# The edge attributes' product as two 64-row tiles of TensorE in a graph layer

**Profile.** The page is one execution under the profiler, slowest core; times in us unless marked ns, Lnnn a source line. Parts: engine busy times, 40 slices in busy tenths (PEclk is TensorE's granted clock), DMA queues, the critical chain, the costliest instruction groups (busy, mean ns, idle before and its releaser), DMA issues.

```text
span 792.8 us, 15433 instructions
## 1 busy us (share of the span) xinstructions
PE 760.4 (96%) x4340; PEld 551.9 (70%) x4340; DVE 679.9 (86%) x2585; ACT 662.5 (84%) x1483; POOL 572.1 (72%) x599
## 2 busy tenths in 40 slices
PE   2899999999999999999999999999999999999992
PEld 1577777677767777776777776777677677767771
DVE  6889899889889988988998998898899889889951
ACT  4778888888988888898888888898888888988880
POOL 6767777777777777777777777777777777777432
PEclk9999999999999999999999999999999999999997
DMA  6547666665666676666566666657666665765521
GB/s 188 191 165 243 221 188 227 228 212 193 238 232 194 236 235 206 205 231 232 193 246 236 198 220 235 225 191 246 235 197 232 235 216 198 238 237 194 180 102 55
DMA packets 75262, 166.00 MB, mean 209 GB/s; under 512 B 39405, under 2 KB 46853, under 8 KB 62765
## 3 DMA queue, kind: packets, MB, share of 16 engines
q1 hardware_dynamic: 54924, 128.53, 46.4%
q0 software_dynamic: 18816, 36.12, 14.6%
q10 hardware_dynamic: 1440, 0.40, 0.3%
HBM read 90.59 MB, written 76.86 MB: 211 GB/s over the span
## 4 chain that ended last, share of the span: by engine, by line
PE 94%; DVE 2%; ACT 1%; DMA 1%; issue 1%; POOL 0%; ACTq 0%; POOLq 0%; DVEq 0%
PE bO L960 22%; PE bP L947 22%; PE bT L938 17%; PE bE L960 5%; PE bP L997 5%; PE bM L1016 5%; PE bP L1000 5%; PE bM L1014 5%; PE bO L954 3%; PE bM L938 1%; PE bE L954 1%; PE bM L1012 1%; DMA b<-in_L_gnn_msg_b_dram 1%; DVE st L699 1%; POOL out_dram L506 0%
## 5 line engine op out<-in xcount | busy, mean ns | idle before, releaser
L506 POOL DMA_INDIRECT out_dram<-xd,row_idx x192 | 191.4, 997 | 82.5 <-issue 58.8
L501 POOL DMA_INDIRECT xs<-in_x_dram,in_idx x188 | 182.5, 970 | 57.3 <-issue 57.0
L501 POOL DMA_INDIRECT xd<-in_x_dram,in_idx x188 | 177.6, 945 | 57.3 <-issue 52.4
L960 PEld LDWEIGHTS bO<-U,uT 128*128 128x128 f32 x1568 | 195.2, 192 | 31.1 <-issue 23.7
L960 PE MATMUL bO<-U,uT 128*128 128x128 f32 x1568 | 209.1, 276 | 0.0
L947 PE MATMUL bP<-hT,U1a 128*128 128x512 f32 x392 | 205.2, 605 | 2.6 <-ACT hT L556 2.6
L619 ACT ACTIVATE uT<-bP,c 128x512 f32<-128x512 f32 x196 | 133.8, 683 | 54.9 <-PE bP L947 54.9
L852 DVE TENSOR_TENSOR xin<-bO,xin 128x512 f32<-128x512 f32 x196 | 134.2, 685 | 33.6 <-PE bO L960 33.6
L561 ACT ACTIVATE y<-xin,shift,rstd 128x128 f32<-128x128 f32 x344 | 159.9, 494 | 0.0
L699 DVE BATCH_NORM_STATS2 st<-xin 128x6 f32<-128x128 f32 x784 | 155.9, 276 | 2.6 <-DMA xin<-in_x_dram 2.6
L769 DVE TENSOR_SCALAR y<-xin,mean,rstd 128x128 f32<-128x128 f32 x440 | 128.9, 360 | 5.1
(11 more groups left out here) (109 smaller groups left out, 922.4 us busy)
## 6 DMA issues: line engine op xcount, KB each, us to landing
xin<-in_x_dram SPq DMA_DIRECT2D x49, 1024.0 KB
out_dram<-xin SPq DMA_DIRECT2D x48, 1024.0 KB, 4.3
erow_dram<-xd SPq DMA_DIRECT2D x48, 256.0 KB
ea<-in_edge_attr_dram SPq DMA_DIRECT2D x49, 128.0 KB
mask<-mask_dram SPq DMA_DIRECT2D x49, 128.0 KB, 3.2
out_dram<-xd,row_idx POOLq DMA_INDIRECT x192
xs<-in_x_dram,in_idx POOLq DMA_INDIRECT x188
xd<-in_x_dram,in_idx POOLq DMA_INDIRECT x188
```

What stands on the lines that cost most here:

```text
L501: pool.indirect_dma_start(t[:, c, :], None, x, bass.IndirectOffsetOnAxis(in_idx[:, g, n, c:c + 1], 0)).then_inc(s_src[g % R], 16)
L506: pool.indirect_dma_start(out, bass.IndirectOffsetOnAxis(table[:, g, c:c + 1], 0), xd[g % R][:, c, :], None, bounds_check=NODES - 1, oob_i ...
L960: last = mm(bank[:, c * D:(c + 1) * D], u[:, c, :], U2[:, :], start=False, stop=c == 3, skip_group_check=seeded)
```

**Timings so far.**

| | before |
|---|---|
| median of three runs (lowest to highest) | 795.48 us (794.22 to 796.3) |
| the profiled execution's own time | 794.61 us |
| its span in the profile | 792.8 us |
| TensorE matmuls busy (PE) | 760.4 us, 96% of the span |
| TensorE weight loads busy (PEld, beside the matmuls) | 551.9 us, 70% |
| VectorE busy (DVE) | 679.9 us, 86% |
| ScalarE busy (ACT) | 662.5 us, 84% |
| GpSimd busy (POOL) | 572.1 us, 72% |
| share of TensorE in the chain that ended last | 94% |
| granted TensorE clock | 0.99 of full speed |

**Computes.**

```python
def _L0_gnn_ref(x, edge_index, edge_attr, msg_w1, msg_b1, msg_w2, msg_b2, upd_w1, upd_b1, upd_w2, upd_b2):
    row, col = (edge_index[0], edge_index[1])
    m_in = jnp.concatenate([x[row], edge_attr], axis=1)      # 25000 x (128 + 64)
    h = jax.nn.relu(m_in @ msg_w1 + msg_b1)                  # msg_w1: 192 x 128
    messages = h @ msg_w2 + msg_b2
    aggregated = jax.ops.segment_sum(messages, col, num_segments=x.shape[0])
    u_in = jnp.concatenate([x, aggregated], axis=1)
    u = jax.nn.relu(u_in @ upd_w1 + upd_b1)
    updated_x = u @ upd_w2 + upd_b2
    return updated_x
edge_index = jnp.stack([src, dst])
h = jnp.maximum(_layernorm(x, axis=-1), 0.0)                 # x: 100000 x 128
return x + _L0_gnn_ref(h, edge_index, edge_attr_64, ...)
```

**Patch.** The two products of the edge attributes take only the 64 partitions in which their weights are not zero. They write 256 columns each, one into `bP[1]` and one into `bE`. The product of `W1a` runs as two products of 256 columns, one into each bank, reading every other block of 128 columns of `hsT`. ScalarE evicts the two banks with two activations of 256 columns each into every other block of `zT`. TensorE also waits, ahead of these products, until the edge output of the group before has left `bE`.

```diff
+        def every_other(t, h):
+            return t[:, :].rearrange("d (j h p) -> d j h p", j=2, h=2)[:, :, h, :]
...
                 act.wait_ge(p_z, g + 1)
-                nc.scalar.activation(zT[:, :], bP[1][:, :], ACT.Relu, bias=b1[:, 0:1]).then_inc(a_z, 1)
+                for h, bank in enumerate((bP[1], bE)):
+                    last = nc.scalar.activation(every_other(zT, h), bank[:, 0:2 * P].rearrange("d (j p) -> d j p", j=2),
+                                                ACT.Relu, bias=b1[:, 0:1])
+                last.then_inc(a_z, 1)
                 evac_u(g, 1)
...
                 pe.wait_ge(a_ea, g + 1)
                 wait(pe, a_z, g)
+                if g == 0:
+                    pe.wait_ge(s_starts, 1)
+                wait(pe, v_oute, g)
+                banks = (bP[1], bE)
                 for h in range(2):
-                    mm(bP[1][:, :].rearrange("d (j h p) -> d j h p", j=2, h=2)[:, :, h, :], W1b[h][:, :],
-                       eaT[:, :].rearrange("d (j p) -> d j p", j=2), start=h == 0, stop=False)
+                    mm(banks[h][:, 0:2 * P], W1b[h][h * DE:h * DE + DE, :], eaT[h * DE:h * DE + DE, :], start=True, stop=False)
                 pe.wait_ge(a_hs, g + 1)
-                mm(bP[1][:, :], W1a[:, :], hsT[:, :], start=False, stop=True).then_inc(p_z, 1)
+                for h in range(2):
+                    last = mm(banks[h][:, 0:2 * P].rearrange("d (j p) -> d j p", j=2), W1a[:, :], every_other(hsT, h),
+                              start=False, stop=True)
+                last.then_inc(p_z, 1)
```

**Outcome.** Change in run time: -0.24%.

| | before | after |
|---|---|---|
| median of 20 runs each (lowest to highest) | 794.46 us (792.66 to 796.57) | 792.95 us (790.92 to 794.36) |
| ratio after / before, 95% interval | | 0.9976 (0.9966 to 0.9985) |
| span in the profile | 792.8 us | 789.3 us |
| TensorE matmuls busy | 760.4 us | 757.1 us |
| ScalarE busy | 662.5 us | 669.2 us |

The change is worth 0.24%, 1.9 us (1.2 to 2.7), by the ratio over all runs; the medians lie 1.5 us apart. The spans differ by more, 3.5 us, but the two profiled executions also had clocks 0.4% apart, so the spans are not used to size the change. The executions of the kernel after took 790.9 to 791.6 us at granted clocks of 0.993 and 0.994, and 794.2 to 794.4 us at 0.988, so a single pair of executions would not show a change of this size.

A forecast was written before the change was run, and what follows sets the result against it. TensorE was taken to bound the kernel; 795.5 us less 10.7 for overlap plus 6.2 for changes of tile size gave 791.0 us. The range was 780 to 804 us, 8 times in 10.

The forecast's parts named there:

- What bounds the kernel: TensorE, busy 96% of the span and 94% of the chain that ended last; a change in product spacing reaches the end.
- The term for the overlap: Attributes' products: only the first tile's second record runs beside the second tile's first; 0.22 us a group, 10.7 us less.
- Full overlap: Attributes' products: both tiles overlap fully, 21.3 us less; with the same changes of tile size, 780.4 us.
- The term for the changes of tile size: TensorE between 128-row and 64-row products, twice a group: each shows a third of a load, 0.06 us; 6.2 us more.
- the way to a slower kernel: Each change of tile shows a whole load, 0.38 us a group or 18.6 us: 803.4 us; slower had chance 0.35.
- The sum: Whole kernel: 795.5 - 10.7 + 6.2 = 791.0 us.
- The best chance: Whole kernel's time: 0.47 for faster, against 0.18 for within 0.3% and 0.35 for slower.
- W1a in two halves adds nothing: W1a's product on TensorE: splitting keeps its columns, and loads were hidden behind 256 columns already; nothing added.
- ScalarE's second eviction stays hidden: ScalarE: two evictions near 372 ns for one of 690, some 0.05 us a group, hidden because zT's reader comes later.
- The wait until `bE` is free costs nothing: TensorE ahead of the attributes' products: bE was read out by 410.83 and is wanted at 412.99, so no cost.

**Why the prediction was right in its direction, and wrong in both terms.**

**Main cause.** The change makes the kernel 1.9 us faster (ratio 0.9976, 0.9966 to 0.9985) because two effects of some 20 us nearly cancel. Streaming two 64-row tiles side by side saves 0.43 us in each of 49 groups, 21 us: with both products put on the same 64 rows, so that only the overlap was gone (this leaves out half of the attributes), the time was 814.49 us against 792.95. Changing TensorE's tile size twice a group loses 0.2 us each time, 0.39 us a group, 19 us: that same run, which keeps the changes and has no overlap, is 2.45% slower than the kernel before (19.5 us), and with four changes a group and no overlap the loss was 38.5 us, once 14.3 us of a wait that this run brought with it are taken off. With the attributes put back over 128 rows and all the rest of the change kept, the time was that of before (ratio 1.0005).

**What bounds the kernel** (TensorE, whose products follow each other without a gap there, so that their spacing reaches the end): right. In each run the median change of the spacing, times 49, gave the timed difference within 2 us, from 2 us to 53.

**The term for the overlap** (of the four matmul records of the attributes' two products only one is hidden, since both records of the first tile come before those of the second; 10.7 us less): mis-sized by half. The records started in pairs, at 410.51 and 410.52 and at 410.83 and 410.84 us in the timeline, so that two of four were hidden, 21 us less. Full overlap had been named as another way, at 21.3 us, and it is what came. The step that failed is the assumed order of a product's two records: they do not keep together when the next product sits on other rows. The Trainium skill, "TensorE: Matmul & The Clock Gate", Part 3 on packing small matmuls, says that matmuls on different row groups start about 4 ns apart; the trace agrees as far as its 0.01 us can show it.

**The term for the changes of tile size** (a third of a 190 ns load each, 6.2 us more): measured three times as large. It measured 0.20 us a change, 19 us in all, just above the whole load of 0.19 us that had been taken for the most that a change could show. The guess counted one loss at each change. The trace has two: about 0.10 us at the change, where the load starts together with its own matmul instead of ahead of it, and about 0.10 us at the next record. With the same columns cut into eight records instead of four (793.77 us, ratio 0.9992) the second loss came once per change and not per record. That every change shows a whole load, 0.38 us a group, had been named as the way to a slower kernel. Its price was the one that held, and it would have made the kernel slower had the overlap been what was forecast. In the run with four changes one load could start 0.03 us ahead of its matmul, and that product took 0.60 us where the next took 0.63: the second 0.10 us is, as far as this one shift shows, the first record's load that nothing hides. How far the first 0.10 us is an emptying of the array was not taken apart. The Trainium skill, "TensorEngine Tiling (Array Packing)", Key Properties, says that changing the tiling mode drains TensorE; the 0.10 us lost at each change itself agree with that, and no run here shows the emptying alone.

**The sum** (4.5 us faster than 795.5, so 791.0 us): the direction held, the size was over twice too large. The two errors, 10.4 us too little gained and 13 us too little lost, covered each other; their difference is the 2.6 us by which the sum was off. That the sum came so near, and on the right side, is luck. The full overlap and the whole load at each change, which the prediction had priced apart at 21.3 us less and 18.6 us more, came together, and with each other they give 2.7 us less. The best chance had been put on faster by over 0.3%, and the measured 0.24% is within 0.3%, which had got 0.18; the interval reaches to 0.34%. The kernel is faster, by less than that line.

**W1a in two halves adds nothing:** right, shown by the run over 128 rows, where each half takes 0.43 or 0.44 us. In the changed kernel the first half takes 0.54 us, but that is the change of tile size ahead of it, for it is 0.44 without one.

**ScalarE's second eviction stays hidden:** right in effect, wrong in size. An eviction of 256 columns into alternate blocks was priced at 372 ns, from a plain copy of that shape, and took 472 and 480 ns. Most of the difference is in the kind of eviction and not in the blocks: at 512 columns in the kernel before, evictions with a ReLU and a bias took 687 ns and those with a ReLU and no bias 598 ns (`hsT`), and these 89 ns on 372 give an estimate of 461 ns. The pair holds ScalarE for 0.71 us where the one held it for 0.57 (415.39 to 415.96 in the kernel before), 0.14 us a group more where 0.05 had been forecast. ScalarE's busy time rose by 6.7 us and the kernel did not notice: `zT` was done at 413.65, the product that reads it started at 414.52.

**The wait until `bE` is free costs nothing:** right. TensorE's waits list none for it, and the run over 128 rows keeps the wait and takes no longer than before.

**What to carry to other kernels.**

Where a product uses only half of TensorE's rows, two tiles of 64 rows with separate banks do stream together, in float32 too, and a visit to that tile size saves half of its streaming. Each visit costs a change in and a change out, 0.4 us together here, so it pays by what is streamed within one visit: 0.87 us of products, as here, little more than breaks even, and the same products gathered from several groups into one visit would save more for one price (an inference; it was not tried). Before counting on such a gain, look in the trace for the first load after the change: where it starts together with its matmul, count a loss of about 0.2 us there, as at each change here.

**What was not expected of the hardware.**

- The two records of a float32 product interleave with those of the next product when it sits on other rows: 410.51, 410.52, 410.83, 410.84, in a program that gives one product after the other.
- The loss at a change of tile size is in two parts: 0.10 us at the change and 0.10 to 0.11 us more between the first record after it and the next, in both directions, from 128 to 64 rows and back.
- Inside the 64-row stretch even records of 128 columns keep their pace of 0.11 us with two loads for each pair, each load 0.19 us long.
